# Preparing the FFN weights between the projections: bursts of 4 tiles at twice as many places, in place of bursts of 4 to 16

**Profile.** How to read it: one execution, slowest core, us unless ns; L and a number is a source line. 1 busy time by engine, 2 the same in 40 slices (tenths; PEclk the granted TensorE clock), 3 DMA queues, 4 the chain that set the end, 5 groups by cost and what they waited for, 6 DMA issues and landing times.

```text
span 7719.4 us, 74826 instructions; the slowest of 8 cores (7599.9 to 7719.4 us)
## 1 busy us (share of the span) xinstructions
PE 5717.2 (74%) x26322; PEld 2505.6 (32%) x26322; DVE 1462.2 (19%) x2194; ACT 1569.7 (20%) x2410; POOL 994.8 (13%) x1375
## 2 busy tenths in 40 slices
PE   3666466678565656666677599999999998898987
PEld 1211111122122224444432144444444443343333
DVE  1122111112111114444443200000000000202012
ACT  1222122234100002222222322222222221000000
POOL 2122211110111110000000000000000001121111
PEclk7776666678777877777778699999999999898877
DMA  9466955654655450221112422222222224666653
GB/s 111 102 116 118 126 99 109 114 103 78 119 105 104 99 105 25 49 51 32 42 55 88 93 54 54 56 59 55 54 54 54 58 57 110 170 161 175 147 152 96
DMA packets 514713, 696.75 MB, mean 90 GB/s; under 512 B 218818, under 2 KB 400594, under 8 KB 512306
## 3 DMA queue, kind: packets, MB, share of 16 engines
q0 software_dynamic: 322656, 438.69, 33.3%
q1 hardware_dynamic: 191698, 253.26, 9.5%
HBM read 658.28 MB, written 205.52 MB: 112 GB/s over the span
## 4 chain that ended last, share of the span: by engine, by line
PE 63%; DMA 17%; DVE 8%; issue 6%; ACT 5%; POOL 1%; DVEq 0%; ACTq 0%; POOLq 0%; SPq 0%
PE psu L1123 12%; PE psg L1135 11%; PE psd L1244 9%; PE pbig L686 6%; PE pbig L580 5%; DMA gdnsl<-gdn_s 4%; DMA fru<-fgt_p 4%; DMA fru<-fup_p 4%; PE pbig L494 3%; PE pso L950 3%; DVE recrow L867 3%; PE patt L844 2%; PE pden L857 2%; PE pband L818 2%; PE paux L405 2%
## 5 line engine op out<-in xcount | busy, mean ns | idle before, releaser
L1244 PE MATMUL psd<-w1lt,gdnsl 128*128 128x512 bf16 x4096 | 969.7, 402 | 45.8 <-DMA gdnsl<-gdn_s 45.8
L1123 PE MATMUL psu<-w,gupsl 128*128 128x512 bf16 x4096 | 942.2, 384 | 0.9 <-ACT w L1092 0.9
L1135 PE MATMUL psg<-w,ggtsl 128*128 128x512 bf16 x4096 | 925.8, 379 | 0.0
L405 PE MATMUL paux<-fru,hfoldup 128*128 128x512 bf16 x512 | 263.7, 534 | 560.7 <-DMA fru<-fgt_p 255.3
L1244 PEld LDWEIGHTS psd<-w1lt,gdnsl 128*128 128x128 bf16 x4096 | 413.6, 102 | 599.7 <-issue 298.6
L418 DVE CAST gtu<-paux 128x512 bf16<-128x512 f32 x384 | 265.4, 691 | 1692.4 <-PE paux L405 1521.2
L1123 PEld LDWEIGHTS psu<-w,gupsl 128*128 128x128 bf16 x4096 | 404.4, 99 | 485.6 <-issue 23.3
L1135 PEld LDWEIGHTS psg<-w,ggtsl 128*128 128x128 bf16 x4096 | 400.7, 98 | 483.4
L686 PE MATMUL pbig<-wpool,xpool 128*128 128x512 bf16 x1792 | 444.1, 414 | 119.3 <-DMA xpool<-xT 66.2
L412 ACT ACTIVATE gtu<-paux 128x512 bf16<-128x512 f32 x384 | 229.3, 597 | 1324.3 <-PE paux L405 1133.3
L1155 DVE TENSOR_TENSOR x1b<-silub,upb 128x512 bf16<-128x512 bf16 x256 | 108.9, 426 | 1883.7 <-ACT silub L1150 1883.7
(11 more groups left out here) (160 smaller groups left out, 5212.1 us busy)
## 6 DMA issues: line engine op xcount, KB each, us to landing
gdnsl<-gdn_s POOLq DMA_DIRECT2D x64, 2048.0 KB, 14.7
xpool<-xT POOLq DMA_DIRECT2D x18, 2048.0 KB, 22.1
fru<-fup_p POOLq DMA_DIRECT2D x256, 128.0 KB, 4.7
gup_s<-gtu SPq DMA_DIRECT2D x64, 512.0 KB, 5.0
fru<-fgt_p POOLq DMA_DIRECT2D x256, 128.0 KB, 4.9
ggt_s<-gtu SPq DMA_DIRECT2D x64, 512.0 KB, 5.0
fru<-fdn_p POOLq DMA_DIRECT2D x256, 128.0 KB, 5.1
gdn_s<-gtu SPq DMA_DIRECT2D x64, 512.0 KB, 6.1
```

What stands on the lines that cost most here:

```text
L405: P.add("t", (lambda l_, jb_: lambda t: t.matmul(psf[:, (jb_ % 2) * 512:(jb_ % 2 + 1) * 512], l_, frhs[:, jb_ % 4, :], start=True, stop=Tr ...
L1123: ins = t.matmul(sl, gupsl[:, i_ % 2, a, :], w2048[:, a, lb_ * 512:(lb_ + 1) * 512], start=(a == 0), stop=(a == 15))
L1135: ins = t.matmul(sl, ggtsl[:, i_ % 2, a, :], w2048[:, a, lb_ * 512:(lb_ + 1) * 512], start=(a == 0), stop=(a == 15))
L1244: ins = t.matmul(sl, gdnsl[:, kc_ % 2, i, :], w1lt[:, i, :], start=(i == 0), stop=(i == 63))
```

**Starting point.**

| | us |
|---|---|
| time before, median of 2 runs | 8005.27 (7912.9 to 8097.64) |
| the profiled execution's own time | 7721.0 |
| span in the profile, slowest core (all cores 7599.9 to 7719.4) | 7719.4 |
| PE busy in the span | 5717.2 (74%) |
| DVE, ACT, POOL busy | 1462.2, 1569.7, 994.8 |
| fold matmuls with the up/gate matrix, x512: busy, idle before them | 263.7, 560.7 |
| fold matmuls with the down matrix, x256: busy, idle before them | 104.9, 226.9 |

**Reference program.**

```python
# L0_attn_ref, cut to the projections
q = _rmsnorm(x @ wq.T + bq, gq).reshape(B, L, H, D)
k = _rmsnorm(x @ wk.T + bk, gk).reshape(B, L, H, D)
v = (x @ wv.T + bv).reshape(B, L, H, D)
# scores of q (5 rolled copies mixed by w_mix) with 16 shifted copies of k,
# softmax over the shifts, weighted sum of the shifted v
out = (attended) @ wo.T + bo
# L0_ffn_ref
x = fwht(x * SU_ug) / SCALE                       # Hadamard over 2048
x_up = x @ W_up.T * (Wscale_ug[:INTER] * SCALE)
x_gate = x @ W_gate.T * (Wscale_ug[INTER:] * SCALE)
x = jax.nn.silu(x_gate) * x_up
x = fwht(x * SU_dp) / SCALE                       # Hadamard over 8192
x = x @ W_down.T * (Wscale_dp * SCALE)
# reference
x = _layernorm(x + _L0_attn_ref(x, ...))
x = _layernorm(x + _L0_ffn_ref(x, ...))
```

**Modification.** A unit of fold work is now at most 4 tiles (`jb0` to `jb0 + 3`) of a row block: the 16 tiles of a row block of W_up or W_gate are 4 units, the 4 tiles of a row block of W_down are 1 unit as before. There are 192 units, where there were 96. In the Q and K stages a unit comes after every second group of matmuls, in the V stages after every group. The order of the tiles and the work on each are the same. By the counts of the loops, the Q stages take 128 tiles (256 before), the K stages 224 (304 before: 256 in bursts of 16 and 48 in bursts of 4), the V stages 416 (208 before).

```diff
--- before.py
+++ after.py
@@ -394,10 +394,10 @@
             frhs = PSB_(f"fr{sfx}", [128, 4, 512], BF16)
             psf = psf_pool if psf_pool is not None else PPS_(f"pf{sfx}", [128, 1024])
 
-            def emit_bl(fw, bl):
+            def emit_bl(fw, bl, jb0=0):
                 wi, src_t, dst_t, lhs, nbl, nj = fw
                 njb = nj // 512
-                for jb in range(njb):
+                for jb in range(jb0, min(jb0 + 4, njb)):
                     P.add("g", (lambda s_, bl_, jb_: lambda g: g.dma_start(
                         out=frhs[:, jb_ % 4, :],
                         in_=s_[bl_][:, jb_ * 512:(jb_ + 1) * 512]))(src_t, bl, jb),
@@ -455,9 +455,9 @@
                 paux = PPS("paux", [128, 1024])
                 prep = paux[:, 0:512]
                 fold_em = make_fold_emitter(PSB, PPS, "u", psf_pool=paux) if "P5" in phases else None
-                fold_work = ([(FOLDS[0], bl) for bl in range(16)] +
-                             [(FOLDS[1], bl) for bl in range(16)] +
-                             [(FOLDS[2], bl) for bl in range(64)]) if fold_em else []
+                fold_work = ([(FOLDS[0], bl, j0) for bl in range(16) for j0 in (0, 4, 8, 12)] +
+                             [(FOLDS[1], bl, j0) for bl in range(16) for j0 in (0, 4, 8, 12)] +
+                             [(FOLDS[2], bl, 0) for bl in range(64)]) if fold_em else []
 
                 def folds(n):
                     for _ in range(n):
@@ -516,7 +516,7 @@
                                     start=(m_ == 0), stop=(m_ == 15)),
                                 reads=[("sqb", m_ % 2), "ones_cb"], writes=["pstat"],
                                 tag=f"qssq{tt}_{m_}"))(m))
-                            if m % 4 == 3:
+                            if m % 2 == 1:
                                 folds(1)
                         tpop(16)
                         P.add("s", lambda s: s.activation(srow[:, :], pstat[:, :], AF.Sqrt,
@@ -710,7 +710,7 @@
                                       reads=[("pb", jb), "bvrep"],
                                       writes=[("p3", tt % 2, 4 * ns + jb)],
                                       tag=f"vev{tt}_{ns}_{jb}")
-                            folds(2)
+                                folds(1)
                         for ei in range(4):
                             def vsp(tt_, ei_):
                                 def f(sy):
```

**Estimate beforehand.** TensorE's own order was taken to set the pace in Q and K stages, with bursts of 16 waiting for loads; 573 us gained there less 185 lost in V stages gave 388 us less, 7,600 us, range 7,350 to 7,760.

**Outcome.** Faster: a run takes 5.6% less time than it did.

The changed kernel is faster. The ratio of its time to that of the kernel before is 0.9435, with a 95% interval from 0.9398 to 0.9472. Its median over 11 runs is 7635.8 us (7220.56 to 7874.04), that of the kernel before over 10 runs 7958.7 us (7632.76 to 8330.93). The profiled span fell from 7719.4 to 7216.7 us, by 502.7.

What follows compares the result with a forecast made beforehand.

Steps and rivals of the forecast that it cites:

- the two starts: Starts of Q and K stages: first fold now stands ahead of two more groups that ran while weights came in; 16 us back.
- a K stage that already had bursts of 4: K stages before the change: 102.4 us with four bursts of 4, only an eviction waited for, about 2.3 us a burst.
- 104 us for a Q stage: Q stages: 16 groups at 3.87 us, eight bursts at 2.3, a tail of 23; four stages give back 304 us.
- 111.6 for a K stage: K stages: 102.4 + 4 x 2.3 us; four save 78 each, three lose 9, together 285 us.
- The V stages were forecast to lose 185 us: V stages take twice the tiles: 990 us against 805 before, from W_down and W_gate units, 32, and 75 for waits on x.
- one term: V stages: 64 W_down turns at about 9.3 us, each unit waiting 6.75 us for the last one's store, plus evictions and two matmuls.
- The turns with W_gate: V stages: 40 units of W_gate at about 7.2 us each, bound by reloading.
- the wait for x: V stages: 75 us for the waits on x.
- The mechanism: V stages: W_down bursts use the same four slots of gtile, so a unit waits 6.75 us for the last one's store.
- the forecast of 388 us less: Whole kernel: gain of 573 us in Q and K stages less a loss of 185 us in the V stages.
- The other side of the prediction: Stores stretch 104 V turns to about 13 us, Q and K bursts wait 3 us each: 370 and 260 us back, near 8,050.

**Why the prediction was right.**

The main cause of the gain is that TensorE no longer stands behind the loads of its own fold tiles in the Q and K stages. Before, a burst with W_up or W_gate had 16 tiles with four load buffers, and 247 waits for loads cost 505 us of TensorE's time there; after, every burst has the four tiles that were loaded during the matmuls ahead of it, and two waits are left, at the two starts, of 113 us together. With the loads of tiles 4 to 15 left out of the kernel before, and nothing else changed, a burst of 16 fell from 22.2 to 11.2 us and the kernel from 7640 to between 7254 and 7264 us.

- The prediction took a K stage that already had bursts of 4 as the model for all, at 2.3 us a burst. It forecast 104 us for a Q stage (its terms add up to 103.3) and 111.6 for a K stage; 102.3 and 110.5 to 111.6 were measured. It forecast 296 and 277 us less for Q and K, starts included; the profile has 311 and 278. That the K figure is so near is partly luck: forecast and result were both read against the slowest core of before, and on six of the eight cores the K stages lost about 250 us.
- The two starts were put at 8 us each, since a first fold in front of more groups waits for the weights behind which its load is queued. The waits are there and were somewhat longer: 53.8 us before the first Q fold and 58.8 before the first K fold, against 42.8 and 44.3 before, so 11.0 and 14.5 us more.
- The V stages were forecast to lose 185 us, and lost 147. Here one term was too large. A turn is a group of 16 matmuls with its burst of 4 tiles; with W_down, whose bursts all use the same four store slots, it was put at 9.3 us, from one store of 6.75 us, and measured 8.5 us, with stores of 5.9 in the median (6.1 in the kernel before, so the row of 6.75 was a slow one). Over 64 turns that is 51 us. The turns with W_gate went the other way, 7.4 us on average, waits for x left out, against 7.2, and the wait for x came out as forecast, 74 us against 75. The mechanism held: with both halves of the store buffer in use the V stages fell by 33 us and the kernel by 40.
- So the forecast of 388 us less became 442 in the profiled stretches, and 0.9435 in the timed runs, which is some 430 us on the kernel before's 7633 to 7680 us.
- The forecast time itself, 7,600 us, was 388 us off a median of 8005 us, and the median measured was 7635.8. That nearness owes something to luck, as the runs of one kernel spread over some 650 us; three runs of the changed kernel, 7221 to 7223 us, lie below the whole range of 7,350 to 7,760. The gain is the fairer measure: 4.8% forecast, 5.65% measured.
- The other side of the prediction, stores stretched to turns of 13 us and load waits of 3 us in each Q and K burst, did not come: the V stages moved 142 GB/s against 102 before, and the time of a W_down store did not grow. Its sum was also wrong: 104 turns of 13 us are 469 us more than the 883 us forecast for them, not 370, and with the load waits this side would have ended near 8,350 us, slower than before, and not at 8,050.

Not named in the prediction was the clock. In the Q stretch the granted clock rose from 0.68 to 0.85, in the K stretch from 0.71 to 0.81; 16 matmuls take 3.6 us at the higher level, 2.4 GHz, and up to 6.4 us where they begin at the lower one, 1.2 GHz, after a burst with pauses. In the busy time of the projection matmuls that is 53 us (711 to 658), so it is a share of the gain and not its cause; it came with the idle time. The Trainium skill, "TensorE: Matmul & The Clock Gate", section "HAM oscillation — how this bites in real kernels", describes this pattern, a wait for a transfer after which the next matmuls start at the lower clock; the 5.73 us for 16 matmuls behind a burst of 8, and 3.61 us behind a burst of 4, agree.

Nor did the prediction say how the gain parts between the two things that the change does. With the changed kernel's distribution of tiles but bursts of 16 in the Q and K stages, the kernel took 7467 and 7499 us, between 7640 before and 7221 after: about 140 to 170 us of the gain come from moving tiles to the V stages, and about 245 to 280 from the short bursts. The second part is what is left after a cost of short bursts: the first folds of Q and K come sooner and wait 113 us for their loads, 59 us more than with bursts of 16.

The Trainium skill, "DMA: Bandwidth & Descriptors", section "Rules for kernel authors", advises to issue a DMA early, compute, and wait on its semaphore late. The kernel before did so for the first four tiles of a burst and for none behind them; this case puts 380 us on the difference.

What stays open: the K stretch of before took 1174 us on the profiled core and 1137 on core 7. Of these 37 us, 27 are longer waits for loads of W_gate (255.3 us against 228.3); why the loads landed later on one core no run tells, so the gain in the K stages is known to some 35 us only.

**What to carry to other kernels.**

When background work is put into an in-order engine's stream, the length of one piece should not exceed what its load buffers hold: the pieces are then fed by the work between them, and twice as many places cost little (here one wait of 1.15 us for an eviction each). Look also at where the first piece falls: here it waits behind the loads of the weights, and the two first pieces hold the 113 us of load waits that are left in the Q and K stages. Look in the trace for a stage that already has the short form, since it gives the price of the change before it is made. Then follow the work to where it piles up: here the last stages, bound by stores and reloads, gave back 147 of 589 us, and using the idle half of the same buffer recovered some of it.

**What was not expected of the hardware.**

With the changed kernel's tiles put into the Q and K stages in bursts of 8, the two stretches took 260 us more than in the changed kernel, and in bursts of 16 they took 257 us more. Halving the burst did make the bursts shorter, by 69 us in all. But each burst of either length was followed by up to 2.7 us of slower matmuls (5.73 us for 16 against 3.63 in one case), and there are three times as many bursts of 8 with projection matmuls behind them, which shows as 40 us more in the busy time of these matmuls; and the first folds, placed earlier, waited 31 us longer. It is not only waits for loads that bring the clock down: with the reloads left out of the kernel before, bursts of 16 took 11.2 us with short waits for evictions, and the 16 matmuls behind one still took 5.14 us. Behind the bursts of 4, 2.3 us long, the 16 matmuls took 3.61 us, but for those right after the two waits at the starts.
